# A five-stage graph network on one core: one block instead of two at the opening, other borders, and another order of the attention's instances

## What was changed

At the opening, the first two blocks become one, with nothing that makes the engines wait for each other between them. Of the seven sets of LSTM weights only two are transposed and split there; the other five go into units 1, 3 and 6 of the first LSTM batch. The two halves of batch 0's input of the LSTM have a semaphore (`x0_half`) each. The first product with `adj` is issued ahead of each transpose of the second half of `adj`. In the last LSTM batch the transposes of the trail's normalized rows (`pe_trail_x1`) go from unit 2 to behind unit 3, with half of a `pe_agg` behind them. In the last attention batch the sums over the last four column blocks go bank by bank (3, 3 and 2 node tiles), and what follows them is done per bank. The calls of the attention are listed in another order on all four engines; the amount of attention work is the same. The diff, cut; of the new order only TensorE's first calls and the last places of `rows(7)` and `spread_shift(7)` are shown. In the list of VectorE, `maximum(7, 5)` to `maximum(7, 7)` now stand ahead of `score(6, 3)`, and `score(0, 0)` stands ahead of `maximum(1, 2)` and behind both `added(4, ...)`.

```diff
-        adj_in = [sem(f"adj_in{n}") for n in range(NT)]
+        adj_in = [sem(f"adj_in{n}") for n in range(4)]
+        adj_second = sem("adj_second")
 ...
-        PROW, PHN = 4, 2
-        LW_BANKS = (0, 1, 4, 0, 1, 4, 0)
+        PROW, PHN = 4, (6, 5)
+        LW_ORDER = (0, 1, 4, 2, 5, 3, 6)
+        LW_BANKS = (0, 1, 4, 5, 4, 5, 4)
+        LW_IN = {1: (2, 3), 3: (4, 5), 6: (6,)}
         W_BANK = 5
+        x0_half, w_read, w3_ok = sem("x0_half"), sem("w_read"), sem("w3_ok")
 ...
-        with nc.Block() as block:
+        opening = ExitStack()
+        block = opening.enter_context(nc.Block())
+
+        def lw_halves(n):
+            n = LW_ORDER[n]
+            hi, lo = (WIh[:, n], WIl[:, n]) if n < NI else (WHh[:, n - NI], WHl[:, n - NI])
+            return hi.rearrange("p g o -> p (g o)"), lo.rearrange("p g o -> p (g o)")
+
+        def pe_weights(pe, n):
+            w = LW_ORDER[n]
+            if n > 3:
+                pe.wait_ge(lw_lo, n - 1)
+            for k in range(4):
+                src = WIs[:, 4 * w + k, :] if w < NI else WHs[:, 4 * (w - NI) + k, :]
+                mm = nc.tensor.transpose(PS[:, LW_BANKS[n], k * P:(k + 1) * P], src, ident[:, :])
+            mm.then_inc(lw_t, 1)
+
+        def act_weights(act, n):
+            act.wait_ge(lw_t, n + 1)
+            hi, _ = lw_halves(n)
+            nc.scalar.activation(hi, PS[:, LW_BANKS[n], :], ACT.Copy).then_inc(lw_hi, 1)
+
+        def dve_weights(dve, n):
+            dve.wait_ge(lw_hi, n + 1)
+            hi, lo = lw_halves(n)
+            nc.vector.tensor_tensor(lo, PS[:, LW_BANKS[n], :], hi.bitcast(F32), ALU.subtract).then_inc(lw_lo, 1)
+
+        if True:
 ...
+                    if n < 4:
+                        dve.wait_ge(adj_in[n], 16)
+                    else:
+                        dve.wait_ge(adj_second, 64)
 ...
+                for n in range(4):
+                    row_total(n)
+                for n in range(4):
+                    adj_low(n)
                 dve.wait_ge(vec_in, 16 * 11)
                 nc.vector.tensor_tensor(lb[:, :], lb[:, :], lb2[:, :], ALU.add).then_inc(lb_ok, 1)
-                for n in range(4):
-                    row_total(n)
-                for n in range(NT):
+                for n in range(4, NT):
 ...
+                inputs(0)
                 dve.wait_ge(mats_in, 16 * 9)
                 for n in range(2):
                     done(nc.vector.tensor_tensor_reduce(junk[:, :], STG[:, :], a_rows[:, n, :], 1.0, 0.0,
 ...
                 done(nc.vector.tensor_reduce(wm[:, :], STG[:, :], AX_X, ALU.add))
                 done(nc.vector.tensor_scalar(wm[:, :], wm[:, :], 1.0 / D, None, ALU.mult))
                 done(nc.vector.tensor_scalar(W3[:, 0:D], STG[:, :], wm[:, 0:1], None, ALU.subtract))
-                done(nc.vector.tensor_copy(W3[:, D:D + 2], wa[:, :]))
-                inputs(0)
-                for n in (4, 5, 6):
-                    weights_low(n)
+                nc.vector.tensor_copy(W3[:, D:D + 2], wa[:, :]).then_inc(w3_ok, 1)
 ...
+                    pe.wait_ge(adj_lo, st + 1)
+                    mm = adj_half(PL, N0h, N0l, 0, sources=[st])
+                    if st == NT - 1:
+                        mm.then_inc(ax_pe, 1)
                     adj_transposes(NT + st)
-                    mm = adj_half(PL, N0h, N0l, 0, sources=[st])
-                mm.then_inc(ax_pe, 1)
 ...
-                adj_half(PHN, N0h, N0l, 0, sources=range(4))
+                adj_half(PHN[0], N0h, N0l, 0, sources=range(4))
                 second_product(1)
-                adj_half(PHN, N0h, N0l, 1, sources=range(4))
-                weights(2)
-                weights(3)
+                pe.wait_ge(w_read, 1)
+                adj_half(PHN[1] - 1, N0h, N0l, 1, sources=range(4))
                 pe.wait_ge(n0_lo, 2)
-                adj_half(PHN, N0h, N0l, 0, sources=range(4, NT)).then_inc(aa_pe, 1)
-                weights(4)
-                weights(5)
-                weights(6)
-                adj_half(PHN, N0h, N0l, 1, sources=range(4, NT)).then_inc(aa_pe, 1)
+                adj_half(PHN[0], N0h, N0l, 0, sources=range(4, NT)).then_inc(aa_pe, 1)
+                adj_half(PHN[1] - 1, N0h, N0l, 1, sources=range(4, NT)).then_inc(aa_pe, 1)
 ...
+            if not later(b, 0) and p == 1:
+                pe.wait_ge(x0_half, 2 if w0 else 1)
+            elif k == 0 and w0 == 0:
 ...
-                if l:
+                if l and not late:
                     pe_trail_x1(pe, l)
             if u == 3:
+                if late:
+                    pe_trail_x1(pe, l)
+                    pe_agg(pe, 0, 1, 0, 3)
 ...
+            if l and u == (3 if late else 2):
+                pt.reach(act, l, 2)
+                nc.scalar.activation(F1[:, :], bank2(PT), ACT.Copy).then_inc(at.sem, 1)
 ...
+            if l and u == (2 if late else 1):
+                norm.scale(dve, nc.vector, l, 1, XN, XN)
 ...
-        with nc.Block() as block:
+        if True:
             @block.tensor
             def _(pe):
                 def batch(b, g, l):
                     for u in range(NU):
                         pe_unit(pe, b, u)
-                        pe_fill(pe, u, g, l)
-                        if g is None and u in (1, 6):
-                            pe_agg(pe, 0, u // 6)
+                        pe_fill(pe, u, g, l, late=g is None)
+                        if l is None:
+                            for n in LW_IN.get(u, ()):
+                                pe_weights(pe, n)
+                        if g is None and u == 1:
+                            pe_agg(pe, 0, 0)
+                        if g is None and u == 6:
+                            pe_agg(pe, 0, 1, 4, NT - 1)
 ...
+                act.wait_ge(w3_ok, 1)
 ...
+        BY_BANK = ((0, 3), (3, 6), (6, 8))
+        LAST_J = 4
 ...
+            def squares_last(k):
+                t0, t1 = BY_BANK[k]
+                act.wait_ge(sum_last, k + 1)
+                opow.reach(act, LAST - 2)
+                nc.scalar.activation(SUM2[:, LAST % 2, t0:t1], SUMR[:, LAST % 2, t0:t1], ACT.Square, scale=math.sqrt(LN_EPS)).then_inc(sum2_last, 1)
+
+            def row_squares_last(k):
+                act.wait_ge(mix_last, k + 1)
+                v_ok.reach(act, LAST)
+                for t in range(*BY_BANK[k]):
+                    ins = nc.scalar.activation(DB[LAST % 2][:, columns(t)], XR[LAST % NR][:, t, :], ACT.Square, scale=1.0 / math.sqrt(D),
+                                               accum_out=OV3[:, LAST % 2, t:t + 1])
+                ins.then_inc(ovar_last, 1)
+
+            def out_scale_last(k):
+                act.wait_ge(pow_last, 3 * k + 3)
+                out_ok.reach(act, LAST - 2)
+                for t in range(*BY_BANK[k]):
+                    ins = nc.scalar.activation(XO[LAST % 2][:, t, :], XR[LAST % NR][:, t, :], ACT.Copy, scale=ORS3[:, LAST % 2, t:t + 1])
+                ins.then_inc(res_last, 1)
 ...
+            def out_power_last(k):
+                ts = slice(*BY_BANK[k])
+                pool.wait_ge(sum2_last, k + 1)
+                pool.wait_ge(res_dve, 2)
+                nc.gpsimd.tensor_tensor(OVE3[:, LAST % 2, ts], SUM2[:, LAST % 2, ts], VE3[:, LAST, ts], ALU.mult).then_inc(pow_last, 1)
+                pool.wait_ge(ovar_last, k + 1)
+                pool.wait_ge(pow_last, 3 * k + 1)
+                nc.gpsimd.tensor_tensor(OVE3[:, LAST % 2, ts], OVE3[:, LAST % 2, ts], OV3[:, LAST % 2, ts], ALU.add).then_inc(pow_last, 1)
+                pool.wait_ge(pow_last, 3 * k + 2)
+                nc.gpsimd.tensor_tensor(ORS3[:, LAST % 2, ts], OVE3[:, LAST % 2, ts], neg_half[:, ts], ALU.pow).then_inc(pow_last, 1)
 ...
+            def totals_last(k):
+                t0, t1 = BY_BANK[k]
+                dve.wait_ge(att_last, k + 1)
+                sum2_ok.reach(dve, LAST - 2)
+                o = PS[:, k, 0:(t1 - t0) * (D + 1)].rearrange("p (n d) -> p n d", d=D + 1)
+                nc.vector.tensor_tensor(SUMR[:, LAST % 2, t0:t1], o[:, :, D], RS3[:, LAST, t0:t1], ALU.mult).then_inc(sum_last, 1)
+
+            def mixed_last(k):
+                dve.wait_ge(sum_last, k + 1)
+                res_ok.reach(dve, LAST - NR)
+                for t in range(*BY_BANK[k]):
+                    ins = nc.vector.scalar_tensor_tensor(out=XR[LAST % NR][:, t, :], in0=XA[:, LAST, t, :], scalar=SUMR[:, LAST % 2, t:t + 1],
+                                                         in1=att(t)[:, 0:D], op0=ALU.mult, op1=ALU.add)
+                ins.then_inc(mix_last, 1)
+
+            def out_scale_last(k):
+                dve.wait_ge(pow_last, 3 * k + 3)
+                out_ok.reach(dve, LAST - 2)
+                for t in range(*BY_BANK[k]):
+                    ins = nc.vector.tensor_scalar(XO[LAST % 2][:, t, :], XR[LAST % NR][:, t, :], ORS3[:, LAST % 2, t:t + 1], None, ALU.mult)
+                ins.then_inc(res_dve, 1)
 ...
-            totals(7)
-            mixed(7)
-            out_scale(7, 1)
+            out_scale(5, 0)
```

(160 more changed lines are left out.)

356 lines of the change are left out of this document (156 added, 200 removed).

## The computation

```python
x = _layernorm(x + _L0_gnn_ref(...))  # h = relu(adj @ (h @ W + b)) twice; then, for p = 1..4, an LSTM over windows of p nodes
x = _layernorm(x + _L1_gnn_ref(...))  # h = relu(h @ w_loop + adj @ (h @ w_neigh) + b) twice; (x + h) * 0.5
x = _layernorm(x + _L2_gnn_ref(...))  # A_hat @ x, x @ W1.T, batchnorm over all batches, relu, @ W2.T, batchnorm
x = _layernorm(x + _L3_gnn_ref(...))  # attention, below

# _L3: for each of the 8 batches
Wh = h @ W;  s1 = Wh @ a1;  s2 = Wh @ a2
e = s1[:, :, None] + s2[:, None, :]
e = where(e >= 0, e, 0.2 * e);  e = where(adj == 0, -inf, e)
h_prime = softmax(e, axis=-1) @ Wh
```

## Where the time went without the edit

| | |
|---|---|
| time, median of 3 | 1171.55 us (1169.87 to 1172.01) |
| the profiled execution: its time | 1170.52 us |
| its span | 1168.6 us |
| PE busy | 1071.5 us (92%) |
| DVE busy | 702.1 us (60%) |
| ACT busy | 534.3 us (46%) |
| POOL busy | 357.2 us (31%) |
| 980 to 1120 us: DVE busy / POOL busy | 138.9 / 133.1 of 140 us |

### Its profile

The page is one execution under the profiler, slowest core; times in us unless marked ns, Lnnn a source line. Parts: engine busy times, 40 slices in busy tenths (PEclk is TensorE's granted clock), DMA queues, the critical chain, the costliest instruction groups (busy, mean ns, idle before and its releaser), DMA issues. The chain is left out here.

```text
span 1168.6 us, 16479 instructions
## 1 busy us (share of the span) xinstructions
PE 1071.5 (92%) x5994; PEld 911.7 (78%) x5994; DVE 702.1 (60%) x1385; ACT 534.3 (46%) x1112; POOL 357.2 (31%) x315
## 2 busy tenths in 40 slices
PE   6797799999999999999999979999999876999985
PEld 5677688878888878878878867877787355999985
DVE  6634663473473474474464374473555659999974
ACT  4275443343343342343343334342233745787776
POOL 2100200140140140140130021030090745999995
PEclk9998899999999999999999999999999889999998
DMA  8010000010010010001002001001010520000111
GB/s 273 1 37 0 19 1 1 1 54 0 0 54 0 0 36 18 0 18 36 0 18 72 0 18 55 1 14 41 6 49 1 195 93 1 2 2 19 38 34 58
DMA packets 34701, 36.93 MB, mean 32 GB/s; under 512 B 1325, under 2 KB 29018, under 8 KB 34650
## 3 DMA queue, kind: packets, MB, share of 16 engines
q1 hardware_dynamic: 34528, 36.25, 9.9%
q10 hardware_dynamic: 90, 0.02, 0.0%
q0 software_dynamic: 32, 0.00, 0.0%
HBM read 27.88 MB, written 8.39 MB: 31 GB/s over the span
## 5 line engine op out<-in xcount | busy, mean ns | idle before, releaser
L801 ACT ACTIVATE gate<-PS,cols 128x256 f32<-128x256 f32 (+2 forms) x312 | 156.0, 566 | 203.4 <-PE PS L94 192.0
L1893 POOL TENSOR_TENSOR VT<-VT,PENT 128x1024 f32<-128x1024 f32 x62 | 131.8, 2156 | 3.6 <-DVE VT L2046 3.6
L92 PE MATMUL PS<-XSh,WIh 128*128 128x256 f32 (+2 forms) x312 | 117.2, 376 | 16.9 <-DVE XSl L850 7.5
L860 DVE TENSOR_TENSOR IG<-gate 128x256 f32<-128x256 f32 (+2 forms) x48 | 24.0, 499 | 174.1 <-ACT gate L801 174.1
L597 POOL TENSOR_SCALAR VE<-MV 128x8 f32<-128x8 f32 x16 | 6.9, 434 | 396.1 <-DVE MV L539 396.1
L2306 PE MATMUL PS<-wh,VT 128*128 128x129 f32 x1024 | 123.5, 279 | 4.8 <-DVE xr L2063 4.8
L92 PE MATMUL PS<-ATh,N0h 128*128 128x512 f32 x320 | 126.7, 396 | 0.0
L93 PE MATMUL PS<-ATl,N0h 128*128 128x512 f32 x320 | 124.9, 390 | 0.0
L94 PE MATMUL PS<-ATh,N0l 128*128 128x512 f32 x320 | 124.8, 390 | 0.0
L2306 PEld LDWEIGHTS PS<-wh,VT 128*128 128x128 f32 x1024 | 120.1, 196 | 5.7 <-issue 3.6
L92 PE MATMUL PS<-ATh,N1h 128*128 128x512 f32 x256 | 105.7, 413 | 2.2 <-DVE N1l L887 1.8
(11 more groups left out here) (266 smaller groups left out, 2382.4 us busy)
## 6 DMA issues: line engine op xcount, KB each, us to landing
NAT<-in_adj_dram SPq DMA_DIRECT2D x8, 512.0 KB, 7.4
XL<-in_x_dram SPq DMA_DIRECT2D x8, 512.0 KB, 4.6
x_dram<-Z SPq DMA_DIRECT2D x8, 512.0 KB, 3.0
XA<-x_dram SPq DMA_DIRECT2D x8, 512.0 KB, 4.0
XN<-in_x_dram SPq DMA_DIRECT2D x7, 512.0 KB, 3.7
out_dram<-xo SPq DMA_DIRECT2D x7, 512.0 KB, 3.2
XL<-x_dram SPq DMA_DIRECT2D x4, 512.0 KB, 4.1
Z<-x_dram SPq DMA_DIRECT2D x4, 512.0 KB, 3.7
```

Source lines behind the costliest of these rows:

```text
L92: nc.tensor.matmul(out_ap, lh, rh, start=start, stop=False, skip_group_check=True)
L801: nc.scalar.activation(gates[g][:, 0:n], PS[:, g, 0:n], ACT.Tanh if g == GATE_G else ACT.Sigmoid, bias=col(C_LSTM + 4 * (p - 1) + g)).then ...
L860: nc.vector.tensor_tensor(ig, gi, gg, ALU.mult)
L1893: nc.gpsimd.tensor_tensor(V[j], V[j], PENT[:, j, :], ALU.add).then_inc(m_ok.sem, 1)
```

## Expected

TensorE was taken to bound the opening, VectorE and GpSimd together the attention; 1171.55 - 5.5 (opening) - 4 (last LSTM batch) - 2.5 (attention) - 1 (end) = 1158.5 us, 8 in 10 between 1149 and 1168 us.

## On the chip

Run time went down by 1.5%.

The kernel after took 1154.38 us (median of 4, 1153.93 to 1154.55) beside 1171.78 us of the kernel before on the same chip: a ratio of 0.9851, 95% interval 0.9834 to 0.9868, so 17.4 us less. I had forecast 1158.5 us, 13 us less. The profiled execution took 1153.93 us, its span is 1152.1 us.

A forecast was written before the change was run, and what follows sets the result against it.

The forecast's parts named there:

- The opening: Start of the kernel up to the first LSTM batch: seam, slow products, transposes and returning costs, put at -5.5 us net.
- 1 us of wait: After the opening: GpSimd must still split the next batch's rows, making about 1 us of wait.
- returning work: First LSTM batch: the five weight sets come back, with 3 us of ScalarE and 3.5 us of VectorE.
- slow matmuls: First gate products after the opening's wait: they run slow, some 1.5 us lost.
- The seam: Where the opening's two blocks meet: TensorE's 5.46 us wait for VectorE's weight splits and input cast goes away.
- The moved weights: Opening: twenty weight transposes leave it, some 2.5 us; their five sets come back in the first LSTM batch.
- The last LSTM batch: TensorE's 4.71 us wait for normalized rows and eight transposes of 1.97 us: a unit and half a sum ahead, -4 us.
- The attention's order: Attention, 980 to 1120 us: first score about 1 us sooner and rows(7) handed out earlier, -2.5 us.
- The end: Last attention batch: TensorE ends some 2 us later, per-bank work gives back about 3 us, so -1 us.
- three chains in line on GpSimd: End of the kernel: per-bank rows, powers and scales give back about 3 us, with three chains in line on GpSimd.
- the range: Whole kernel: measured time between 1149 and 1168 us, 8 times in 10.

## Review

### Why the time fell by 17 us and not by 13, and why the direction was right

**The main cause is idle time of TensorE that went away in three places: behind its first transposes, at the seam of the two blocks, and in the last LSTM batch. What the forecast undersized is the opening.** In the traces 10.0 of the 16.5 us are gone before the first LSTM batch ends, 5.7 us between there and the attention, and only 0.8 us in the whole attention with its end. The forecast was 5.5, 4 and 3.5 us.

**The opening, term by term.** The first gate product starts at 47.65 us instead of 58.16 us, 10.5 us sooner. Of this 5.46 us are the wait at the seam, 2.6 us come from the start (the product behind all transposes of `adj` begins at 28.64 instead of 31.24 us), and what is left, 2.45 us, is the length of the twenty weight transposes that moved out. From the first gate product to the end of the first LSTM batch the kernel after then takes 0.5 us more. The forecast had 5.46 and 2.5 us for the seam and the transposes, nothing for the start, and 2.5 us more behind the gate product (1 us of wait and 3 us of returning work, less 1.5 us of slow matmuls). So it missed 2.6 us at the start and 2 us behind the gate product.

**The seam: right.** The claim was that TensorE waits 5.46 us at the meeting of the blocks while VectorE works off its list, that the first products then run slow, and that the wait goes. It went. With the two blocks apart again and all else kept, the wait was back at 5.15 us, the matmuls at 0.63 us, and the kernel took 1159.5 us, 0.9% below the kernel before where the kernel after is 1.5% below it, so about 7 us more; in the traces the delay was 4.8 us at the end of the first LSTM batch and 5.3 us at the end. The meeting takes 0.5 us. The rest is work on VectorE that the first unit has no need of. The forecast named the splitting of the weights (1.89 us) as part of that work; with it gone the wait came back as long as before. Two small instructions beside GpSimd's took 1.00 and 2.33 us there, and 0.29 and 0.17 us in the kernel before. TensorE's granted clock was 0.76 of full from 46 to 60 us with the blocks apart, and 1.00 without the gap. On such gaps the Trainium skill, "TensorE: Matmul & The Clock Gate", Part 1, says that the slower of the two clocks is the default and activity releases it; the two traces agree.

**VectorE's start: the step that was missing.** The forecast counted nothing for the order of VectorE's first instructions. Before, VectorE waited for two bias vectors (its sum at 9.27 us) while the first parts of `adj` lay ready, did four row totals in a line, and split the first part of `adj` only at 13.99 us; TensorE waited 2.35 us for it. Now the totals run as the data land. Put back alone, the old order cost 4.5 us by the medians (1157.88 beside 1153.37 us) and 5.0 us at the end of the first LSTM batch. That shows the cause, but it is more than the change gained: from the first transpose to the product behind them all it is 22.5 us in the kernel before, 19.0 us in the kernel after and 23.9 us with the old order put back, where some matmuls ran at 0.63 us that did not in the kernel before. The gain is thus 2.6 us as the traces stand, and 3.6 us counted from the first transpose, as `adj` landed 0.96 us later in the trace of the kernel after. The row of the wait was in the trace of the kernel before, and I had read it and left it out of the sum.

**The moved weights: a smaller term than I made of it, and not settled.** I counted 2.5 us gained and about 3 us of work coming back. With the five sets put back in the opening the first gate product came 2.7 us later, so the gain is there. One profiled execution had 0.6 us of it left at the end of the first LSTM batch, no more than that point varies by with the same opening (131.4 to 132.2 us in four traces); the medians say 3.7 us (1157.07 beside 1153.37 us). So the returned work costs 2.1 us by the trace and nothing by the medians, in both cases less than the forecast's 3 us.

**The last LSTM batch: right, and larger.** The claim was that a wait of 4.71 us for the normalized rows of the trail (the second layer of the batch before) and the slow eight transposes behind it go away, worth 4 us. They did, the transposes take 1.04 us instead of 1.97 us, and the stage is 5.7 us shorter. With this part alone put back the stage had its old 806.2 us to a tenth, beside 799.1 to 801.6 us in all seven traces that have the change; by the ratio that kernel was some 10 us slower, and what makes the rest is not known. What I had left out: the later products' wait for the trail's split rows fell too, from 1.8 to 0.5 us, while waits for the gates and the LSTM's split input rose by 1.0 us.

**The attention's order: wrong.** I forecast 2.5 us from a sooner first score and from handing out `rows(7)` earlier. The first mask came 0.2 us sooner in its stage, and the stretch of the masks got 1.2 us longer (169.0 instead of 167.8 us). Counted from the first mask, `rows(7)` did end earlier, at 145.7 instead of 148.9 us, but the transposes of its result stand on TensorE behind the sums of block 4 of the batch before and start at 152.2 instead of 151.6 us; VectorE still sat 5.46 us for them (7.1 us before). Nor was there much to win at that wait: I had GpSimd standing about 2 us with it, and before its next mask there GpSimd was idle for 0.92 us. In the whole stretch GpSimd was busy for 160.3 of 169.0 us and VectorE for 159.5 us (161.0 and 159.6 of 167.8 us before). With the old order in all four lists and the rest of the change kept, the kernel took 1153.24 us, and its ratio of 0.9849 is that of the kernel after. That an order can't shorten the work of engines that are busy almost throughout was in the forecast; I should have kept to it.

**The end: near in its net, by luck in its terms.** I forecast 1 us: TensorE later by 2 us, as it waits for the last exponential, and 3 us back from doing rows, powers and scales per bank. From GpSimd's last mask to the end it is 1.8 us less. TensorE waits 3.26 us, and its sums end 7.5 instead of 5.0 us after the last exponential, 2.5 us later. From the last sum to the end of the span it takes 5.8 instead of 12.3 us, so the work per bank gave back 6.4 us and not 3. And the last exponential itself ended 4.4 instead of 2.3 us after GpSimd's last mask, 2.1 us that the forecast did not have: the two masks that VectorE does ended at 1136.6 us, and ScalarE had waited 2.03 us for the first of them. I had feared three chains in line on GpSimd at the full 1.65 us for a power; on three or two columns a power took 0.85 and 0.70 us. This part was not run alone, so the traces show its lengths but no run gives its worth.

**Why the range held.** The undersized opening and trail (by 4.5 and 1.7 us) and the oversized attention and end (by 2.7 us together) partly cancel in the traces: 3.5 us more than the 13 us forecast, and 4.4 us by the timed medians. That they cancel is luck. Nor do the parts put back one at a time add up: by their ratios the seam, the start, the weights and the trail cost 7.0, 5.1, 4.2 and 10.3 us, 26.6 us where the whole change gave 17.4 us. So the causes rest on these runs, and the sizes on the lengths in the traces of the kernels before and after.

### What to carry to other kernels

Where two blocks meet, look not at the meeting but at what stands last in the slowest engine's list: the first work behind the border needs little of it, and a semaphore on that little is worth the idle time and the slow clock behind it. At the start of a kernel, place each small transfer's consumer behind the work whose data are already there; one wait for two bias vectors at the head of VectorE's list was worth 2.6 us in the change, and 4.5 us when it was put back. Don't reorder a stage whose limiting engines have almost no idle time (GpSimd and VectorE were busy for 161.0 and 159.6 of 167.8 us): the order gave nothing, while moving one wait of 4.71 us on TensorE behind work that was ready gave 5.7 us. And don't take what a part costs when it is put back alone for what it gave in the change.

### What the runs showed of the hardware

- A copy of 128x2 elements on VectorE took 2.35 us in the kernel after, and 2.33 us with the blocks apart, as long as GpSimd's subtraction beside it (2.36 and 2.33 us); in the kernel before, with GpSimd idle, the same copy took 0.17 us. There the cast of the LSTM's second half fell beside the subtraction instead and took 1.76 us, where the cast of the first half took 0.43 us. In the kernel after, the copy held ScalarE's first gates back by 3.05 us. The Trainium skill, "GPSIMD Engine Reference", section 1, calls GpSimd's SBUF interfaces shared with VectorE, with contention for VectorE instructions in a 2-port mode or with two SBUF inputs; the trace agrees that they contend, as far as a one-input copy can show it.
- The same 64 matmuls of the last batch took 7.41 us in the kernel after, at a granted clock of 1.00, and 10.30 us with the old order of the attention, at 0.70 (both from 1136 to 1147 us), behind waits of 3.26 and 2.83 us: the longer wait had the faster clock. What a wait costs behind it can't be read from its length alone.
- GpSimd's power took 1.65 us on 128x8 elements, 0.85 us on 128x3 and 0.70 us on 128x2.
